# Reordering GpSimd's constants, weight splits and state additions around VectorE's work in a two-layer kernel

## What was changed

Only the programs of GpSimd and, at one place, TensorE change. In the first block GpSimd's constants go ahead of the key weights, and the low part of the key weights and both parts of the value weights wait until VectorE has written all 8 normalised row tiles. In the attention block the splits of the two inner projections' weights follow the second and the third row tile instead of both following the first. In the last block `add_state` waits for more of VectorE's comparisons, and the low part of the last hidden tile is made in two pieces, with `down` waiting for each.

```diff
                     pool.memset(zero[:, :], 0.0).then_inc(s_zero, 1)
-                    pool.wait_ge(wk_in, 32)
-                    split_hi(pool, w_k_h[:, :, :, :], w_k[:, :, :, :]).then_inc(wk_split, 1)
-                    pool.wait_ge(wk_split, 1)
-                    pool.tensor_tensor(w_k_l[:, :, :, :], w_k[:, :, :, :],
-                                       w_k_h[:, :, :, :].bitcast(F32), ALU.subtract).then_inc(wk_split, 1)
-                    pool.wait_ge(wv_in, 48)
-                    split_hi(pool, w_v_h[:, :, :], w_v[:, :, :]).then_inc(wv_split, 1)
-                    pool.wait_ge(wv_split, 1)
-                    pool.tensor_tensor(w_v_l[:, :, :], w_v[:, :, :],
-                                       w_v_h[:, :, :].bitcast(F32), ALU.subtract).then_inc(wv_split, 1)
                     for e in range(NE):
                         pool.memset(iota[:, :, e], float(e)).then_inc(s_const, 1)
...
                     pool.affine_select(out=before[:, :], in_=ones[:, :], compare_op=ALU.is_gt, fill=0.0,
                                        base=0, pattern=[[1, P]], channel_multiplier=-1).then_inc(s_const, 1)
+                    pool.wait_ge(wk_in, 32)
+                    split_hi(pool, w_k_h[:, :, :, :], w_k[:, :, :, :]).then_inc(wk_split, 1)
+
+                    pool.wait_ge(norm.xn, NT)
+                    pool.wait_ge(wk_split, 1)
+                    pool.tensor_tensor(w_k_l[:, :, :, :], w_k[:, :, :, :],
+                                       w_k_h[:, :, :, :].bitcast(F32), ALU.subtract).then_inc(wk_split, 1)
+                    pool.wait_ge(wv_in, 48)
+                    split_hi(pool, w_v_h[:, :, :], w_v[:, :, :]).then_inc(wv_split, 1)
+                    pool.wait_ge(wv_split, 1)
+                    pool.tensor_tensor(w_v_l[:, :, :], w_v[:, :, :],
+                                       w_v_h[:, :, :].bitcast(F32), ALU.subtract).then_inc(wv_split, 1)
                     split_index_weights(pool, 0)
...
-                        if j > 0:
-                            continue
-                        pool.wait_ge(wx_in, 16)
-                        split_hi(pool, w_xh[:, :, :], w_xs[:, :, :]).then_inc(wx_split, 1)
...
-                        pool.tensor_tensor(w_dl[:, :], w_ds[:, :], w_dh[:, :].bitcast(F32),
-                                           ALU.subtract).then_inc(wd_split, 1)
+                        if j == 1:
+                            split_x()
+                        if j == 2:
+                            split_d()
...
+                    def lo_halves(i):
+                        pool.wait_ge(dn_ps, i)
+                        for m in range(2):
+                            pool.wait_ge(ht_cp, 4 * i + 2 * m + 2)
+                            part = slice(m * FC // 2, (m + 1) * FC // 2)
+                            pool.tensor_tensor(hT_l[:, part, :], hT[:, part, :], hT_h[:, part, :].bitcast(F32),
+                                               ALU.subtract).then_inc(ht_lo, 1)
...
                         if p + 2 < NU:
                             scale_inputs(p + 2)
 
+                        if p == 1:
+                            pool.wait_ge(s_cmp, 4)
+                        if p == 2:
+                            pool.wait_ge(s_sparse, 4)
+                        if 1 in phases and t + 1 < NT:
+                            pool.wait_ge(s_cmp, 7 * (t + 1) + 4)
                         if 2 in phases and t + 1 < NT:
                             pool.wait_ge(s_cmp, 7 * (t + 1) + 7)
                         if 3 in phases and t + 1 < NT:
@@
                             add_state(p - 1)
                         if p == 1:
                             skip(1)
-                        if 1 in phases:
+                        if 1 in phases and t + 1 < NT:
                             lo_parts(t)
+                        elif 1 in phases:
+                            lo_halves(t)
                     add_state(NU - 1)
...
                     def down(i, half):
-                        pe.wait_ge(ht_lo, i + 1)
+                        pe.wait_ge(ht_lo, i + 1 + (half if i == NT - 1 else 0))
```

More of the change, by code:

```diff
@@ L1285, in then, with split_x, split_d @@
                         pool.wait_ge(y_sum, n[0])
+                    def split_x():
+                        pool.wait_ge(wx_in, 16)
+                        split_hi(pool, w_xh[:, :, :], w_xs[:, :, :]).then_inc(wx_split, 1)
+                        pool.wait_ge(wx_split, 1)
+                        pool.tensor_tensor(w_xl[:, :, :], w_xs[:, :, :], w_xh[:, :, :].bitcast(F32),
+                                           ALU.subtract).then_inc(wx_split, 1)
+                    def split_d():
+                        pool.wait_ge(wd_in, 16)
+                        split_hi(pool, w_dh[:, :], w_ds[:, :]).then_inc(wd_split, 1)
+                        pool.wait_ge(wd_split, 1)
+                        pool.tensor_tensor(w_dl[:, :], w_ds[:, :], w_dh[:, :].bitcast(F32),
+                                           ALU.subtract).then_inc(wd_split, 1)
                     FETCH = 4
```

## The program it belongs to

```python
x = L0_attn_x                                   # (2, 512, 256) f32: 1024 tokens
xn = _layernorm(x, axis=-1)
x = x + _L0_attn_ref(xn, ...) + _L0_ffn_ref(xn, ...)   # top-32 indexed attention; 8 experts, 2 per token
xn = _layernorm(x, axis=-1)
x = x + _L1_attn_ref(xn, ...) + _L1_ffn_ref(xn, ...)   # 16-state selective scan; 2:4 sparse gated MLP
return x

# _L0_attn_ref: index keys and attention keys
ki = hadamard(x @ wk_idx); k = x @ wk; v = x @ wv
# _L1_attn_ref, one step of the scan
dA = jnp.exp(dt_t[..., None] * A)
h = dA * h + (dt_t * x_t)[..., None] * Bp_t[:, None, :]
y = jnp.einsum('bdn,bn->bd', h, C_t)
# _L1_ffn_ref: of each group of 4 hidden values the 2 largest by magnitude stay
h = jax.nn.silu(x @ w_gate) * (x @ w_up)
return _sparsify_2to4(h) @ w_down
```

## Where the time went without the edit

| | |
|---|---|
| median of 3 runs | 752.55 us (750.49 to 757.7) |
| profiled execution, its own time / span | 752.66 us / 751.0 us |
| granted TensorE clock, mean of the span | 0.974 |
| TensorE busy | 680.5 us (91%) |
| VectorE busy | 592.1 us (79%) |
| ScalarE busy | 428.7 us (57%) |
| GpSimd busy | 319.2 us (43%) |

### Its profile

The page is one execution under the profiler, slowest core; times in us unless marked ns, Lnnn a source line. Parts: engine busy times, 40 slices in busy tenths (PEclk is TensorE's granted clock), DMA queues, the critical chain, the costliest instruction groups (busy, mean ns, idle before and its releaser), DMA issues. The chain is left out here.

```text
span 751.0 us, 13596 instructions
## 1 busy us (share of the span) xinstructions
PE 680.5 (91%) x3862; PEld 558.6 (74%) x3863; DVE 592.1 (79%) x1417; ACT 428.7 (57%) x963; POOL 319.2 (43%) x495
## 2 busy tenths in 40 slices
PE   3899999799999996999999989999898787999986
PEld 2788888456666654888888878888786676788875
DVE  6389898755555556888888889888696988999996
ACT  2376666422222223666566665666656768979793
POOL 6111165300100115477655654542215645667665
PEclk9999999899999999999999999999999998999999
DMA  7344265011111103222111111110100000000000
GB/s 253 102 142 157 99 215 197 15 35 43 50 49 42 43 22 98 74 84 74 52 56 42 43 52 34 50 36 29 29 2 0 1 1 0 1 2 15 15 2 29
DMA packets 34981, 42.94 MB, mean 57 GB/s; under 512 B 4720, under 2 KB 31152, under 8 KB 33904
## 3 DMA queue, kind: packets, MB, share of 16 engines
q1 hardware_dynamic: 32336, 35.21, 14.7%
q0 software_dynamic: 2592, 7.08, 2.8%
HBM read 33.10 MB, written 9.18 MB: 56 GB/s over the span
## 5 line engine op out<-in xcount | busy, mean ns | idle before, releaser
L1452 ACT ACTIVATE sc<-sc,nmax 128x128 f32<-128x128 f32 (+3 forms) x128 | 71.4, 559 | 57.9 <-DVE nmax L1519 57.8
L807 PE MATMUL ps<-ew,xT 128*128 x184 | 84.6, 603 | 0.8 <-ACT xT L840 0.5
L2017 DVE TENSOR_TENSOR_SCAN hs<-da,ps 128x512 f32<-128x512 f32 x64 | 74.3, 1200 | 0.6 <-PE ps L1806 0.6
L1378 PE MATMUL ps<-ident,sc 128*128 128x128 f32 x320 | 58.1, 280 | 10.6 <-DVE sc L1528 9.9
L1528 DVE TENSOR_SCALAR sc<-sc,rrec 128x128 f32<-128x128 f32 (+3 forms) x128 | 63.7, 498 | 4.5
L771 POOL DMA_DIRECT2D y_scratch<-e_y x22 | 12.0, 546 | 123.7 <-DVE e_y L870 123.7
L1533 DVE TENSOR_TENSOR pT_l<-ps,pT_h 128x128 fp32r<-128x128 f32 (+3 forms) x128 | 61.7, 484 | 3.3 <-ACT pT_h L1445 0.9
L1445 ACT ACTIVATE pT_h<-ps 128x128 fp32r<-128x128 f32 (+3 forms) x128 | 55.1, 430 | 16.1 <-PE ps L1378 13.4
L589 DVE SCALAR_TENSOR_TENSOR index<-irelu,small,index 128x128 f32<-128x128 f32 (+3 forms) x128 | 63.4, 552 | 0.8
L1519 DVE CUSTOM_DVE_ANT_0 sc<-ps,index 128x128 f32<-128x128 f32 (+3 forms) x128 | 60.8, 483 | 3.4 <-PE ps L59 1.1
L64 POOL TENSOR_SCALAR wq_h<-wq_raw 128x256 fp32r<-128x256 f32 x48 | 19.9, 415 | 102.4 <-PE ps L59 64.8
(11 more groups left out here) (240 smaller groups left out, 2179.7 us busy)
## 6 DMA issues: line engine op xcount, KB each, us to landing
ew<-in_L_experts SPq DMA_DIRECT2D x8, 1536.0 KB
wq_raw<-in_L_attn_wq SPq DMA_DIRECT2D x32, 128.0 KB, 2.2
wo_raw<-in_L_attn_wo SPq DMA_DIRECT2D x32, 128.0 KB, 2.2
slots_scratch<-zero_row SPq DMA_DIRECT2D x1, 2944.0 KB, 10.9
xg<-slots_scratch SPq DMA_DIRECT2D x23, 128.0 KB, 2.0
y_scratch<-e_y POOLq DMA_DIRECT2D x22, 128.0 KB, 2.0
wq_raw<-in_L_attn_wq_idx SPq DMA_DIRECT2D x16, 128.0 KB, 2.4
xg<-in_L_mlp SPq DMA_DIRECT2D x8, 256.0 KB, 2.6
```

What stands on the lines that cost most here:

```text
L807: last = pe.matmul(ps[:, bank, :], xT[:, u, k, :], ewf[:, bass.ds(e * WE + (at + k * HE), HE)], start=k == 0, stop=k == KD - 1)
L1378: last = pe.transpose(ps[:, PT0 + j % 2, n * P:(n + 1) * P], pr[:, u, j, n * P:(n + 1) * P], ident[:, :])
L1452: act.activation(pr[:, u, j, 0:width(j)], sc[:, u, j, 0:width(j)], ACT.Exp, bias=nmax[:, u, j:j + 1], scale=-1.0, accum_out=rowsum[:, u, j ...
L2017: dve.tensor_tensor_scan(hs[:, p % RH, k, :], da[:, p % RD, k, :], ps[:, DB + k, :], 0.0, ALU.mult, ALU.add).then_inc(s_scan, 1)
```

## On the chip

About level: a run takes 0.46% less time than it did.

The kernel after took 749.62 us (median of 22 runs, 747.71 to 751.51) beside 753.56 us for the kernel before (22 runs, 749.46 to 757.7). The ratio is 0.9954, with a 95% interval of 0.994 to 0.9969: 3.5 us faster (2.3 to 4.5) by the ratio, where the medians lie 3.9 us apart. The profiled execution took 748.98 us, with a span of 747.4 us.

A forecast was written before the change was run, and what follows sets the result against it. VectorE's row scaling was taken to set the key matmuls' start, with TensorE driving what follows and VectorE nearly always busy in the last block. Sum: 752.55 - 2.7 - 1.3 = 748.5 us, range 745.3 to 751.6.

The forecast's parts named there:

- the first step: First block: first four row tiles fall from 4.74 to 1.87 us, so key matmuls start 2.7 us earlier.
- The step of the last block: Last block: GpSimd's addition gated behind VectorE's comparison, which falls from 899 towards 680 ns; net gain 1.3 us.
- the delayed low part: Last block: the addition pushes GpSimd's low part about 1.3 us later, on to the bf16 counting; charged 1 us.
- The 0.5 us at the first tile: Last block: the gate perhaps also saves about 0.5 us at the first tile's keep.
- the two pieces of the last low half: Kernel's end: gain nothing; low part ends at 742.71 us, TensorE turns last states until about 743.6.
- the spread weight splits: Attention block: spreading the splits of the inner projections' weights lies off the path; no gain counted.

## Afterwards

### Why the sum came out near, with one step too small and one that gained nothing

**The main cause: VectorE's rows no longer wait behind GpSimd.** The first block's reorder accounts for all of the 3.5 us gained: made alone it took 749.07 us against 753.48 (5.0 us faster, 3.3 to 6.7), while all the rest of the change made alone took 754.18 us (ratio 1.0014, 0.9988 to 1.0039). The trace shows the path: before, the first four of VectorE's eight normalised rows took 4.74 us beside GpSimd's splits and constants; after, both fours take 1.38 us, the key matmuls start at 12.52 instead of 16.32 us, and the last block's first scan at 568.55 instead of 572.78. The eight rows one by one, shortest, median and longest in ns, before and then after:

```profile
L151 DVE TENSOR_SCALAR xn<-acc,mv,rstd x8: 402/505/2603, 8.2 to 14.5; 128x256 f32<-128x256 f32 x8
```

```profile
L151 DVE TENSOR_SCALAR xn<-acc,mv,rstd x8: 406/410/414, 8.2 to 10.7; 128x256 f32<-128x256 f32 x8
```

The longest ran from 9.98 to 12.58 us: beside GpSimd's subtraction for the value weights until 10.82, and for the other 1.76 us beside GpSimd's constants. The prediction named the splits alone. When the same constants were moved ahead but the splits did not wait for the rows, the key matmuls started at 15.61 us and the kernel took 752.74 us (ratio 0.9987, 0.996 to 1.0014). With them moved, other splits took their place beside the rows. So the filled idle time alone does not pay: of the 3.8 us at the key matmuls the moved constants bring 0.7, and the wait brings the rest. The wait with the constants left in their old place was not run.

The Trainium skill says, on its page "SBUF — State Buffer" in the section "Who interferes with whom", that VectorE's scalar operations in a two-port mode, and its operations with two SBUF inputs against a reading GpSimd instruction, share a port pair with GpSimd, and that whoever comes second waits until the first is done. The trace agrees for the first row: rows took 406 to 414 ns when the splits waited; the row that began at 8.25 us beside the 1.26 us subtraction took 1.37 us and ended at 9.61, when the subtraction had ended at 9.46. The 2.60 us row waited past the end of the subtraction beside it.

**The size of the first step was too small.** The prediction took the first four rows down to the 1.87 us of the second four and shifted the key matmuls by 2.7 us; they moved by 3.8. The term that was mis-sized is the undisturbed duration: the second four were themselves disturbed, by GpSimd's splits of the next weights (a row that started at 13.44 us, beside a subtraction that ran from 13.33 to 14.10, took 0.81), and without them four rows take 1.38. That is 3.36 us for the first four and 0.49 for the second, 3.85 in all. The fastest of the eight rows before, 402 ns, would have given it: four of those are 1.6 us at most, not 1.87.

**The step of the last block gained nothing, and in the traces it cost time.** The prediction reckoned 1.75 us saved on the first comparison, 0.5 us more at the first tile, less 1 us for the delayed low part: a net gain of 1.3 from the gates, by which GpSimd's addition waits for VectorE's comparison. By time, the run of all but the first block's reorder excludes a gain above 0.9 us; whether there is a loss it does not show. The saving is real as busy time (899 to 682 ns, 8 times), but it is not saved time. Nor was it spread as the mean suggests: before, the comparison took 1.36, 1.59 and 0.84 us in the second, third and last tile, and 0.67 to 0.69 in the other five.

In the four traces without the gate behind the comparison, the time from the first scan to VectorE's last operation is 172.7, 173.2, 173.2 and 175.5 us (the last is the kernel before, whose mean granted clock was 0.88 from 610 to 650 us); in the three with it 176.0, 176.1 and 177.8 us (the last with a clock of 0.88 and 0.83 in the ten microseconds from 590 and from 600 us). Between the first block's reorder alone (173.2) and the whole change (176.1) 1.6 of the 2.9 us are a drop of the clock, told below, and 1.3 are left. These traces are single executions: the three short ones come from executions 3.5 to 3.9 us below the median of their kernels (745.61 beside 749.07, 744.41 beside 748.31, 748.9 beside 752.74), the three with the gate from executions within 1.3 us of theirs.

Without the gate behind the comparison, and with all the rest, the kernel took 748.31 us against 754.47 (ratio 0.9924, 0.9902 to 0.9946), where the whole change has 0.9954 (0.994 to 0.9969). The difference is 2.3 us by the middle values, but the intervals overlap slightly. With the gate added to the first block's reorder the kernel took 750.01 us (0.994, 0.9919 to 0.9962), beside 749.07 (0.9934) without it. So a loss by the gate is likely, and its size by time is not sharp.

Where the saving went is read from the traces.

The 0.5 us at the first tile: there VectorE keeps the chosen hidden values in four operations, which GpSimd's work no longer stretches. Before, in the timeline, with the second tile's first comparison behind them:

```profile
591.38 2.80 DVE L2082 SCALAR_TENSOR_TENSOR f_hid<-f_cmp,f_hid 128x256 f32<-128x256 bf16 x4
...
603.50 1.36 DVE L2053 TENSOR_TENSOR index<-f_mag 128x512 f32<-128x512 f32 x1 [1.51 <-ACT f_mag L1933]
```

After:

```profile
587.19 1.71 DVE L2106 SCALAR_TENSOR_TENSOR f_hid<-f_cmp,f_hid 128x256 f32<-128x256 bf16 x4
...
599.25 0.69 DVE L2077 TENSOR_TENSOR index<-f_mag 128x512 f32<-128x512 f32 x1 [2.55 <-ACT f_mag L1957]
```

The four took 1.1 us less, twice what was predicted, but VectorE then waited 1.0 us longer for ScalarE, and the first tile, from its first comparison to the next tile's, took 20.8 us both times.

First, part of the saving on the comparison fell into a wait. In the third tile the comparison takes 1.59 us in the old last block and 0.68 with the gate, but VectorE then waits 0.81 us for TensorE before the next inputs (timeline of the kernel after):

```profile
634.85 1.29 DVE L1098 TENSOR_TENSOR index<-ps,xn 128x512 f32<-128x512 f32 x2 [0.81 <-PE ps L1042]
```

With the old last block behind the new first block the same operation starts at 634.78 us, within 0.1 us, as the tile's first comparisons had (624.22 and 624.26 us). The 0.9 us saved between are gone. Of the 0.7 us saved in the second tile 0.5 stay (24.97 against 25.47 us for that tile).

Second, the addition that waits pushes the low part 1.0 to 1.1 us later behind the tile's first comparison, on to other operations of VectorE. With the change (timeline of the kernel after, two places):

```profile
687.02 2.38 POOL L1754 TENSOR_TENSOR kT_l<-xn,kT_h 128x1024 fp32r<-128x1024 f32 x1
...
688.64 1.30 DVE L2123 TENSOR_TENSOR acc<-acc,own 128x512 f32<-128x512 f32 x1
...
724.42 2.38 POOL L1754 TENSOR_TENSOR kT_l<-xn,kT_h 128x1024 fp32r<-128x1024 f32 x1
...
726.04 0.90 DVE L2091 TENSOR_TENSOR f_cmp<-f_cmp 128x256 bf16<-128x256 bf16 x1
```

The same two places with the first block's reorder alone:

```profile
685.56 2.35 POOL L1748 TENSOR_TENSOR kT_l<-xn,kT_h 128x1024 fp32r<-128x1024 f32 x1 [2.95 <-DVE f_cmp L2063]
...
688.31 0.69 DVE L2101 TENSOR_TENSOR acc<-acc,own 128x512 f32<-128x512 f32 x1
...
720.74 2.35 POOL L1748 TENSOR_TENSOR kT_l<-xn,kT_h 128x1024 fp32r<-128x1024 f32 x1 [2.53 <-DVE f_cmp L2063]
...
723.50 0.28 DVE L2069 TENSOR_TENSOR f_cmp<-f_cmp 128x256 bf16<-128x256 bf16 x1
```

Without the gate the low part has ended (685.56 + 2.35 = 687.91 us) when VectorE's closing sum starts at 688.31, which takes 0.69 us; with the gate it ends at 689.40, and the sum, started at 688.64, takes 1.30. In the last tile the count takes 0.90 us instead of 0.28. The tile of the closing sum became 0.8 us longer (19.82 against 19.03 from one first comparison to the next), the stretch from the last first comparison to VectorE's last operation 0.7 us longer (24.00 against 23.33).

Third, in the kernel after the last tile but one became 1.6 us longer (17.58 against 16.00 us). The stretches of three microseconds there show TensorE's busy time, then the granted clock. With the change:

```profile
705.05:708.05 3.00, 1.15 (x8) 1.00 0.00 0
708.05:711.05 3.00, 3.00 (x17) 0.54 0.02 5
```

With the first block's reorder alone:

```profile
703.93:706.93 3.00, 1.13 (x8) 1.00 0.00 0
706.93:709.93 3.00, 3.00 (x28) 1.00 0.03 5
```

Behind an equal pause of TensorE (1.15 and 1.13 us busy of 3), the mean granted clock is 0.54 in one and 1.00 in the other: most of the stretch ran at the lower of its two levels, 1.2 GHz instead of 2.4, with 17 matmuls instead of 28. In the kernel after, ScalarE then sat idle 3.11 us for its Silu, and VectorE 1.62 us for ScalarE. The same drop showed with all but the first block's reorder, but not when the gate was added alone to the first block's reorder (16.15 us for that tile). So the gate by itself did not bring the drop there, and what does stays open. The four traces without the gate have no drop there, but drops in other tiles, and three of them are of fast executions, as said; that the gates make drops more frequent is not shown.

**The end and the weight splits.** That the two pieces of the last low half would bring nothing was right: they were done at 737.97 us, and TensorE was turning states behind VectorE's addition at 739.32 us. That the spread weight splits lie off the path fits the run of all but the first block, which gained nothing, but they were not timed alone.

**The sum.** 4.0 us were predicted and 3.5 measured: a first step that was too small and a last one that gained nothing cancelled in part. That the number came so near is in part luck.

### What to carry to other kernels

Where VectorE's short operations set the start of a long stretch, keep GpSimd's work that isn't needed yet behind them by a semaphore; the undisturbed price is the minimum of the group's durations, not the sum of the neighbouring group, which may be disturbed as well. Delaying GpSimd's work to spare one group also delays what stands behind it in GpSimd's order: look up which operations of VectorE the shifted work will meet, and, tile by tile, whether VectorE merely waits longer afterwards. When several such changes are made together, time each block's part alone, since a gain in one can hide a loss in another.

### What the runs showed of the hardware that was not expected

A blocked row of VectorE did not always get its turn when one instruction of GpSimd ended and the next began. In the kernel before, the row that started at 9.98 us took 2.60 us, to 12.58; the subtraction beside it ended at 10.82, then GpSimd ran its constants one after another until 12.44, and the row ended 0.14 us after that. The row before it but one had ended at 9.61, between a subtraction that ended at 9.46 and the end of the copy behind it at 9.91. With the constants moved ahead and no wait, rows got through between the splits, and the longest of them took 0.99 us. That it is the constants that let no row through is read from these rows and was not tested.

An operation on 4 values can cost as much as a row: the addition of epsilon took 0.97 us beside the 1.26 us subtraction (constants ahead, no wait), against 0.17 us in the kernel after.

The lead was not carried evenly by the stages in the two profiled executions. In the kernel after, the value matmuls ended 5.1 us ahead, since TensorE ran its key matmuls at the full rate almost from the first (0.39 us each from 13.07 us, where before they took 0.63 us until 19.0); the query matmuls behind them then ran between 24 and 30 us at a mean granted clock of 0.77 and 0.66, and 3.5 us of the lead was left by 39 us.
